# The first attention stage recut into eight rounds of 256 tokens by four key heads, with dense work of three token groups inside it

### What does this kernel compute?

```python
x = x + attn_a(layernorm(x))   # 32 query heads, 8 key heads, head size 8
x = x + ffn(layernorm(x))      # ternary weights, 640 hidden, squared relu
x = x + attn_b(layernorm(x))   # 16 query heads, 4 key heads, head size 16
x = x + ffn(layernorm(x))

# attn_a, for each of the 8 key heads (4 query heads share one), all softmaxes separate:
# 1. compressed: keys and values of 16-token blocks, pooled by a small MLP, plus one memory key
c_out = softmax(where(ck_last < n, q @ ck, NEG)) @ cv
# 2. fine: the 8 blocks with the largest mean compressed score, plus the own block, causal
sel_vals, sel_idx = top_k(softmax(csim.mean(over the 4 query heads)), 8)
f_out = softmax(rope(q) @ rope(k)[selected and own blocks]) @ v
# 3. window: own and previous 64-token window, at most 64 back
s_out = softmax(where(smask, rope(q) @ rope(k), NEG)) @ v
out = (g0 * c_out + g1 * f_out + g2 * s_out) @ w_out      # g = sigmoid(x @ w_gate + b)
```

### Which lines change?

Attention A is cut into 8 rounds: four quarters of the tokens (256 each) by two halves of the key heads (4 each). A round has four steps, one for each key head, of 6, 10, 14 or 18 score banks by its quarter, 384 in all as before. The matmuls for maxima write pairs of banks, so that VectorE reduces up to 1,024 columns at once (16 compressed, 32 window, 172 fine reductions). The score side has three banks in place of two, shared with all else that ScalarE reads; there is one accumulator bank in place of two, and the value matmuls come in groups of three or four banks. The causal mask of the scores leaves TensorE: GpSimd clears the triangle in the probabilities (96 operations). The query operands of a round are loaded for four heads and 256 tokens; window keys get a buffer of their own, filled from the keys in SBUF. The dense work of the token groups 0 to 2 (two tiles each), and the making of the ternary weights, run inside attention A, on GpSimd in part (root and squares); the dense stage keeps the last group of two tiles. The select of tiles for attention B no longer waits for a part of that stage.

The diff, cut:

```diff
--- before.py
+++ after.py
...
-R_MAX, R_BLK = 48, 64
-Q_PARTS, K_PARTS = (0, 1, 2, 0, 1, 0), (0, 0, 0, 1, 1, 2)
+R_BLK, R_MAX, R_ALL = 48, 112, 114
+Q_ROWS, K_PARTS = ((0, 3), (3, 2), (5, 1)), (0, 0, 0, 1, 1, 2)
 PAD, VW, VB = WIN, 32, DA + 1
-NBUF = 3
+ROUNDS, SLOTS, SPAN = 8, 4, 256
+NBQ, NBC, NBW, NBV = 2, 4, 3, 3
+WKEYS = PAD + SPAN
+def round_of(r):
+    return r // 2, SLOTS * (r % 2)
...
+def load_compressed(eng, S, A, r):
+    for row, n in Q_ROWS:
+        eng.dma_start(A["Qc"][r % NBC][DA * row:DA * (row + n)].rearrange("r u g t -> r (u g t)"),
+                      S["qd"][r % 2, r // 2, 0:n].rearrange("s d x -> (s d) x")).then_inc(A["s_lc"][r % NBC], 16)
+def load_queries(eng, S, A, r, half):
+    lo, size = 2 * half, 2 * GA * SPAN
+    for row, n in Q_ROWS:
+        src = S["qd"][r % 2, r // 2, 3:3 + n, :, size * half:size * half + size].rearrange("s d x -> (s d) x")
+        eng.dma_start(A["Q"][r % NBQ][DA * row:DA * (row + n), :, lo:lo + 2].rearrange("r z u g t -> r z (u g t)"),
+                      src.unsqueeze(1).broadcast_to([DA * n, 2, size])).then_inc(A["s_lq"][r % NBQ][half], 16)
...
+def load_window_keys(eng, A, r):
+    T, u0 = round_of(r)
+    lo = PAD if T == 0 else 0
+    for z in range(2):
+        eng.dma_start(A["KW"][r % NBW][0:R_BLK, :, z, lo:WKEYS],
+                      A["K"][0:R_BLK, u0:u0 + SLOTS, SPAN * T - PAD + lo:SPAN * T + SPAN]).then_inc(A["s_lw"][r % NBW], 16)
...
-A_BANKS = [(T, kind, i) for T in range(4)
-           for kind, i in [("c", 0), ("w", 2 * T), ("w", 2 * T + 1)]
-           + [("f", 2 * kt + gp) for kt in range(2 * T + 1) for gp in range(2)] + [("h", 2 * T + 1)]]
-NBANK = len(A_BANKS)
...
+def step_banks(T):
+    return ([("f", 2 * T, 0), ("f", 2 * T, 1), ("h", 2 * T + 1, 0), ("c", 0, 0), ("w", 0, 0), ("w", 1, 0)]
+            + [("f", kt, gp) for kt in range(2 * T) for gp in range(2)])
+def step_groups(T):
+    return [(0, 3), (3, 6)] + [(6 + 4 * i, 10 + 4 * i) for i in range(T)]
+NTRI = 3
+STEPS = [(r, j) for r in range(ROUNDS) for j in range(SLOTS)]
+STEP_AT = [sum(6 + 4 * (q // 2) for q, _ in STEPS[:n]) for n in range(len(STEPS) + 1)]
+NEXP = STEP_AT[-1]
+def fine_items(T):
+    if T == 0:
+        return [(u, 1, 0, GA, 1) for u in range(SLOTS)] + [(u, 0, 0, GA, 2) for u in (0, 2)]
+    if T == 1:
+        return [(u, t, g, 2, 1) for u in range(SLOTS) for t in (2, 3) for g in (0, 2)]
+    return [(u, t, g, 1, 1) for u in range(SLOTS) for t in (2 * T, 2 * T + 1) for g in range(GA)]
+SEL_STEPS = (["mem", "imax", "chi", "clo", "esum", "thr"] + [f"top{t}" for t in range(8)] + ["above", "kept", "sought"]
+             + [f"rep{t}" for t in range(8)] + ["sel"])
+SEL_COST = {"esum": 0.65, "above": 0.15, "kept": 0.15, "sought": 0.15, "sel": 0.4}
+LAG, LAG_TRI, COLS_AT, OUT_AT, AHEAD = 3, 4, 0.3, 3.4, 9
+ROWS_USED = ("rcp",)
 OUT_POOL = ("wgt", "prod", "add", "sum")
-TOTAL_AT = 14
-TURN_AT, TURN_APART, AHEAD, AHEAD_FIRST = 18, 7, 9, 5
-EARLY = 3
-def ring_round(r):
+DENSE_IN = {2: 0, 4: 1, 7: 2}
+def round_work(r):
     v, w = r + 1, r + 2
-    compressed = [(0.65, "comp", w, c) for c in range(4)] + [(1.7, "imp", w, 0)] if w < UA else []
-    if r == -2:
-        return compressed
-    windows = [(0.62 + 0.16 * SEL_PACE[1 + i], "win", v, i) for i in range(QT)] if v < UA else []
-    if r == -1:
-        out = (windows[:EARLY] + [(0, "turn bias", v, 0), (0, "turn max1", v, 0)] + windows[EARLY:] + compressed)
+    seq = []
+    wins = [(1.25, "win", v, i) for i in range(SLOTS)] if v < ROUNDS else []
+    if w < ROUNDS:
+        seq += wins[:2] + [(1.25, "comp", w, 0), (1.25, "comp", w, 1), (1.5, "imp", w, 0)] + wins[2:]
     else:
-        out = compressed + windows
-    if v < UA:
-        for i, (_, _, ng, _, n) in enumerate(A_FINE):
-            steps = sum(SEL_PACE[1 + QT + i:2 + QT + i])
-            out.append((0.125 + ng * n / 960 + 0.16 * steps + (0.6 if i == len(A_FINE) - 1 else 0), "fine", v, i))
-            if i == TURN_AT and w < UA:
-                out.append((0, "turn bias", w, 0))
-            if i == TURN_AT + TURN_APART and w < UA:
-                out.append((0, "turn max1", w, 0))
+        seq += wins
+    if v < ROUNDS:
+        seq += [(0.15 + n * ng * P * (t + 1) / 960.0, "fine", v, i)
+                for i, (u, t, g, ng, n) in enumerate(fine_items(v // 2))]
+    return seq
...
+    for r in range(ROUNDS):
+        lo = STEP_AT[SLOTS * r] - (AHEAD if r else 0)
+        hi = STEP_AT[SLOTS * (r + 1)] - AHEAD
+        seq = round_work(r)
+        after = sum(1 for e in seq[seq.index(next(e for e in seq if e[1] == "imp")):]) if r + 2 < ROUNDS else 0
+        seq = with_selection(seq, r + 2, max(2, -(-26 * 10 // (6 * after)))) if after else seq
+        total, done = sum(e[0] for e in seq) or 1.0, 0.0
+        for cost, tag, v, i in seq:
+            at = max(lo + (hi - lo) * done / total, STEP_AT[SLOTS * r] + 6 if r and (tag, i) == ("win", 2) else at)
+            put(at, tag, v, i)
+            if tag == "select":
+                plan += [(at + 3, "turn bias", v, 0), (at + 3.1, "turn max1", v, 0)]
+            done += cost
+            if tag == "fine" and i == len(fine_items(v // 2)) - 1:
+                plan += [(hi, "split", v, 0), (hi + 1.5, "turn max2", v, 0)]
+    for n, (r, j) in enumerate(STEPS):
+        last = STEP_AT[n + 1] - 1
+        T = r // 2
+        for k in range(6 + 4 * T):
+            plan.append((STEP_AT[n] + k, "score", n, k))
+            if k < NTRI:
+                plan.append((STEP_AT[n] + k + 0.9, "tri", n, k))
+        for g, (_, hi) in enumerate(step_groups(T)):
+            plan.append((STEP_AT[n] + hi - 1 + (LAG_TRI if g == 0 else LAG) + 0.2, "values", n, g))
+        plan.append((last + LAG + COLS_AT, "cols", n, 0))
+        plan.append((last + LAG + OUT_AT, "out", n, 0))
+        plan.append((last + LAG + OUT_AT + 2.5, "rcp", n, 0))
+        plan.append((last + LAG + OUT_AT + 2.6, "weigh", n, 0))
+        if n:
+            plan.append((STEP_AT[n] - 5, "fill", n, 0))
+        else:
+            plan.append((-150, "fill", n, 0))
+    for r, m in DENSE_IN.items():
+        base = STEP_AT[SLOTS * r] + 16
+        for d, tag in ((0, "datt"), (3.5, "dproj"), (4.5, "dstat"), (7, "dvar"), (8, "dpow"), (12, "dnorm"),
+                       (13.5, "drows"), (17.5, "dhid0"), (20.5, "dhid1"), (23.5, "dhid2"),
+                       (18.9, "dsq0"), (21.9, "dsq1"), (24.9, "dsq2"), (28.5, "dlayer")):
+            plan.append((base + d, tag, m, 0))
+    t = STEP_AT[SLOTS]
+    for d, tag in ((0, "tabs"), (6, "tsum"), (10, "total"), (14, "tcut0"), (20, "tcut1")):
+        plan.append((t + d, tag, 0, 0))
...
+        NP = 8
         probs = m.sb("A_probs", [P, NP, GRP])
...
+                    if r + 2 < ROUNDS:
+                        sp.wait_ge(s_pv, STEP_AT[n + 2])
+                        load_queries(sp, S, A, r + 2, 0)
+                        bias_rows(r + 2, 0)
+                        comp_max_rows(r + 2)
+                    if r + 1 < ROUNDS:
+                        max_rows(r + 1)
+                    if r + 2 < ROUNDS:
+                        sp.wait_ge(s_pv, STEP_AT[n + 4])
+                        load_queries(sp, S, A, r + 2, 1)
+                        bias_rows(r + 2, 1)
...
+                def into_act(e):
+                    wait(te, s_ar, a_at[e] - 3)
+                    return act_slot(e)
+                def into_dve(e):
+                    wait(te, s_dr, d_at[e] - 2)
+                    return dve_slot(e)
...
                     elif kind == "f":
-                        kt, gp = i // 2, i % 2
-                        last = nc.tensor.matmul(out, K[p][:, 0, PAD + P * kt:PAD + P * kt + P],
-                                                Q[p][:, 0, 2 * gp:2 * gp + 2, 2 * P * T:2 * P * (T + 1)],
-                                                start=True, stop=True, skip_group_check=True)
-                        if kt == 2 * T:
-                            o = out.rearrange("p (g q) -> p g q", g=2)[:, :, 0:P]
-                            last = nc.tensor.matmul(o, identb[:], caus_k[:].unsqueeze(1).broadcast_to([P, 2, P]),
-                                                    start=False, stop=True, skip_group_check=True)
+                        last = add(out, K[0:R_ALL, u0 + j, P * i:P * i + P], q[0:R_ALL, 0, j, 2 * gp:2 * gp + 2, :], True)
                     else:
-                        nc.tensor.matmul(out, K[p][:, 0, PAD + P * i:PAD + P * i + P],
-                                         Q[p][:, 0, :, P * i:P * i + P], start=True, stop=True, skip_group_check=True)
-                        last = nc.tensor.matmul(out.rearrange("p (g q) -> p g q", g=GA), identb[:],
-                                                caus_k[:].unsqueeze(1).broadcast_to([P, GA, P]), start=False, stop=True,
-                                                skip_group_check=True)
+                        last = add(out, K[0:R_ALL, u0 + j, P * i:P * i + P], q[0:R_ALL, 0, j, :, P:2 * P], True)
```

(169 more changed lines are left out.)

1150 lines of the change are left out of this document (572 added, 578 removed).

### What does the profiler show before the change?

The page is one execution under the profiler, slowest core; times in us unless marked ns, Lnnn a source line. Parts: engine busy times, 40 slices in busy tenths (PEclk is TensorE's granted clock), DMA queues, the critical chain, the costliest instruction groups (busy, mean ns, idle before and its releaser), DMA issues. The chain is left out here.

```text
span 846.7 us, 19762 instructions; the slowest of 8 cores (838.9 to 846.7 us)
## 1 busy us (share of the span) xinstructions
PE 691.9 (82%) x6504; PEld 348.2 (41%) x6504; DVE 512.5 (61%) x1142; ACT 393.4 (46%) x715; POOL 112.4 (13%) x216
## 2 busy tenths in 40 slices
PE   2971567998988979899879999978956589998757
PEld 2431423434433434344334443336833344453246
DVE  3575798766766757677557676305454687774042
ACT  1233301554655646556445667852214035666611
POOL 2055720100201102002011010210100000000000
PEclk9875557889999989999889999989978679999979
DMA  7645241311213143122031000008002200300000
GB/s 175 132 124 144 64 72 36 47 43 30 43 36 55 29 134 55 46 32 52 24 54 27 5 2 4 2 16 172 1 0 57 72 27 2 87 1 3 1 0 26
DMA packets 27945, 40.88 MB, mean 48 GB/s; under 512 B 9881, under 2 KB 20473, under 8 KB 26265
## 3 DMA queue, kind: packets, MB, share of 16 engines
q1 hardware_dynamic: 27785, 39.59, 21.4%
q0 software_dynamic: 64, 0.03, 0.0%
HBM read 29.14 MB, written 5.77 MB: 41 GB/s over the span
## 5 line engine op out<-in xcount | busy, mean ns | idle before, releaser
L1078 ACT ACTIVATE A_probs<-A_psum 128x512 f32<-128x512 f32 x384 | 222.8, 596 | 166.3 <-PE A_psum L985 87.6
L1160 DVE TENSOR_REDUCE A_max<-A_psum 128x1 f32<-128x512 f32 (+3 forms) x304 | 189.9, 655 | 69.4 <-PE A_psum L911 46.6
L906 PE MATMUL A_psum<-K,Q 128*128 128x512 bf16 (+3 forms) x384 | 115.8, 352 | 9.6 <-DVE A_max L1160 8.3
L985 PE MATMUL A_psum<-Q,K 128*128 128x512 bf16 x256 | 101.4, 401 | 0.9
L2234 DVE TENSOR_REDUCE B_max<-B_psum 128x1 f32<-128x512 f32 x128 | 81.0, 684 | 22.5 <-PE B_psum L2082 21.4
L2216 ACT ACTIVATE B_probs<-B_psum 128x512 f32<-128x512 f32 x128 | 72.1, 596 | 43.6 <-PE B_psum L2082 42.8
L1024 PE MATMUL A_psum<-A_probs,Vf 128*32 128x256 f32 x1024 | 86.5, 411 | 0.0
L906 PEld LDWEIGHTS A_psum<-K,Q 128*128 128x128 bf16 x384 | 33.2, 100 | 78.4 <-issue 66.3
L2082 PE MATMUL B_psum<-B_Kb,B_Q 128*128 128x512 bf16 (+3 forms) x128 | 47.1, 368 | 12.6 <-PEq L1727 10.6
L1156 DVE TENSOR_REDUCE A_max<-A_psum 128x4 f32<-128x512 f32 x64 | 42.8, 685 | 15.4 <-PE A_psum L896 15.0
L911 PE MATMUL A_psum<-A_causal_q,A_identb 128*128 128x128 bf16 (+2 forms) x176 | 45.5, 258 | 3.1 <-issue 3.1
(11 more groups left out here) (283 smaller groups left out, 1111.0 us busy)
## 6 DMA issues: line engine op xcount, KB each, us to landing
Q<-qd SPq DMA_DIRECT2D x48, 128.0 KB
Q<-A_biasT SPq DMA_DIRECT2D x8, 512.0 KB, 4.5
qd<-p_split SPq DMA_DIRECT2D x4, 768.0 KB, 4.7
B_Dk<-in_b_dk SPq DMA_DIRECT2D x8, 384.0 KB
K<-kd SPq DMA_DIRECT2D x48, 48.0 KB
Qc<-qd SPq DMA_DIRECT2D x8, 192.0 KB
X<-in_x SPq DMA_DIRECT2D x4, 256.0 KB, 4.8
rope_q<-in_rope_q SPq DMA_DIRECT2D x1, 1024.0 KB, 13.1
```

The lines of the kernel that those rows point to most:

```text
L906: last = nc.tensor.matmul(o[:, g, :], Q[p][:, 0, g0 + g, P * t:P * t + P], K[p][:, 0, PAD + lo:PAD + lo + n], start=(g == 0), stop=True, s ...
L985: last = nc.tensor.matmul(out, K[p][:, 0, PAD + P * kt:PAD + P * kt + P], Q[p][:, 0, 2 * gp:2 * gp + 2, 2 * P * T:2 * P * (T + 1)], start= ...
L1078: nc.scalar.activation(probs[:, k % NP, :], psum[:, SCORE_BANK + k % 2, :], ACT.Exp, scale=SCALE_A).then_inc(s_p, 1)
L1160: op = nc.vector.reduce_max(dst, src[:, 0:ng * n].rearrange("p (g k) -> p g k", g=ng), AX)
```

### How fast was the old version?

| what | value |
|---|---|
| three runs | 842.39, 845.75, 845.1 us; median 845.1 |
| profiled execution, span of the slowest core | 846.7 us (cores 838.9 to 846.7) |
| busy TensorE / VectorE / ScalarE / GpSimd | 691.9 (82%) / 512.5 (61%) / 393.4 (46%) / 112.4 us (13%) |
| mean granted TensorE clock of that core | 0.883 |
| exponentials of attention A | 384 of 128x512, 596 ns each, 222.8 us busy |
| DMA | 40.88 MB in 27945 packets |

### Did it help?

The edit cost 4.0% of the run time.

The kernel after the change took 878.31 us (median of four runs, 872.79 to 881.81) beside 845.42 us before: a ratio of 1.0395, 95% interval 1.0344 to 1.0445, so slower by 33 us. The profiled execution spans 876.0 us on its slowest core; the one before 846.7.

What follows compares the result with a forecast made beforehand. The prediction took TensorE as the limit inside the rounds of attention A. From 845 us it took 18 for the lead and 29 for the dense tail and added 10 for the body: 808 us, range 778 to 845.

Steps and rivals of the forecast that it cites:

- the step on the body: Between first and last exponential of attention A, 416 us: masks out, dense matmuls in, partly absorbed by idle time; net +10 us.
- The stretch ahead of the first exponential: First window matmul to first exponential, 57 us: fewer fine reductions needed, six of double width in place of 38; 18 us less.
- The dense tail: Last exponential to the last layer's matmuls, 59 us: only one group of two tiles remains, about 30 us; 29 us less.
- masks out (-15): In the body: score masks leave TensorE, 30.4 us busy, of which half was counted because they overlap neighbours.
- three groups of dense work in (+36): In the body: three quarters of the dense matmuls move in, about 12 us a group, so 36 us more.
- some 11 us of the dense work taken in by TensorE's idle time: In the body: idle time, some 45 us in all, takes part of the added matmuls; TensorE waits less often.
- loads and a short score side in the early rounds: Early rounds of attention A: maxima and loads have little score work to hide behind; a doubt without a size.
- The way to slower that was named: In the body: values wait for GpSimd triangles and one accumulator, 2 us in each of 32 steps, 872 us; slower 0.12.

Runs made afterwards that it cites:

- the new order: The changed kernel with only the order of its streamed maxima altered, compressed maxima first, then windows and fine maxima by head pairs: 808.9 us, ratio 0.9625.

### Why was the prediction wrong?

The prediction said 808 us: 18 us less ahead of the first exponential of attention A, 29 less behind the last, 10 more between them (the body). Measured were 878 us beside 845. What failed is the step on the body: its matmuls were reckoned about right, its waits and its clock were not.

**Main cause.** In the change as made, the streamed maxima (matmuls and reductions that find the row maxima of later rounds) are badly placed among the score banks, in two ways. First, TensorE stopped eight times, 35.5 us in all, for query loads that could start only when an earlier round had released its half of a buffer. Without the loads of rounds 2 to 7 (which then work on old queries), in the same order, the kernel took 842.3 us, a ratio to the kernel before of 1.0055 in place of 1.0395: 29 us. Second, the plan held one window item back to the sixth bank of each round and with it everything behind it, so that up to eight items of maxima came in a row. Even without the stops ScalarE then got no score bank for up to 11.2 us, while TensorE ran at VectorE's pace and its clock fell to half. Taking away this hold as well gave 805.3 us, ratio 0.9644: another 35 us. Each of these two figures is uncertain by some 6 us, as the intervals of the ratios are about 0.005 to either side. With the same instructions merely in a better order, all loads kept, the ratio was 0.9625, which recovers 65 us; so it was the places of the maxima and not the traffic of the loads.

**The stretch ahead of the first exponential, minus 18: about right.** The first exponential came at 130.7 us in place of 144.4, 14 us earlier. The first round needs six fine reductions of double width, as the prediction reckoned. From the first window matmul to the first exponential VectorE's busy time fell from 47.9 to 27.9 us, but the stretch only from 57 to 45; no run shows what holds the rest. Of the 25.4 us that the prediction read as the 38 fine reductions of a whole head, at most 23.1 are theirs.

**The dense tail, minus 29: right.** From the last exponential to the last layer's matmuls pass 32.6 us in place of 59.2, 27 less.

**The body, plus 10: this step failed.** It took 485 us in place of 416, plus 69. The prediction added up matmuls: masks out (-15), three groups of dense work in (+36), and some 11 us of the dense work taken in by TensorE's idle time. The first two were near. The masks were worth 12 us of busy time (402 us, and 414 with them back). The dense work was 10.6 us a group in place of the 12 taken. What the prediction sized wrongly was waiting, and with it the clock. It took 45 us of idle time from one stretch of the kernel before, whose whole body has 32, and expected three score banks, pairs and grouped values to let TensorE wait less. Idle time rose from 32 to 83 us, and busy time by 18 us while the clock fell from 0.94 to 0.90.

With the maxima in the better order the body took 415 us: 376 us busy at a clock of 0.98, 8 less than before the change though dense work is included, and 39 us idle. So the waits fell to near those of before, not below them. The ratio of 0.9625 is 814 us on the 845 of before, near the 808 that the prediction had for the change as made, but partly by luck: 14 and 27 us less in place of 18 and 29, and 1 us less in the body in place of 10 more, at a clock that the prediction did not reckon with.

The prediction had the number of query buffers (two) and the line with the sixth bank before it, in the diff. It named loads and a short score side in the early rounds as a doubt and gave it no price. Two readings would have shown where it comes from: the load of round r+2 waits for values of round r, and its first user stands next in TensorE's order; and a running maximum in a plan moves all that follows, not one item.

**The way to slower that was named was not the one taken.** The prediction gave 872 us for values waiting on GpSimd's triangles and on the one accumulator. The time came near, the cause did not. TensorE shows no stop put down to the triangles in the body, and with the masks back on TensorE and no triangles the kernel was not faster (883 us; ratio 1.0532 against 1.0395, with intervals that just meet). The one accumulator was not tried by itself.

**Moving the dense work brought nothing.** It was the largest gain in the prediction's list, and its price stood in the next term, less what TensorE's idle time was to take in. With the better order the kernel took 808.9 us with the work inside and 807.9 us with it behind, ratios 0.9625 and 0.9628: the body grew by 31 us and the part behind shrank by 27. TensorE was idle for 39 us of the body with the dense work in it and for 40 without: the added matmuls filled none of the gaps, they made the body longer.

**The clock.** In the change as made, the granted clock is 0.50 for four microseconds behind the longest stop, 6.35 us. Behind seven of the eight stops (3.0 to 6.35 us) the next two to three microseconds are at 0.50; behind the shortest, 2.0 us, they are at 0.96. The Trainium skill, "TensorE: Matmul & The Clock Gate", in "HAM oscillation — how this bites in real kernels", tells of a kernel whose waits for DMA between bursts of matmuls throw it to half rate each time; this trace agrees for those seven. In the microseconds before them the clock was 1.00 six times and 0.61 once. A heap of maxima does the same without a stop. In the kernel without the query loads the clock over the heap is 0.81, then 0.54, then 0.50, with no gap of TensorE above 1.43 us. In the change as made, the same heap comes behind a stop of 3.0 us and stays at 0.50 for eleven microseconds, with TensorE busy for 7.9 of them. The next section of that page of the Trainium skill, "A second HAM failure mode: psum-queue depth-cycling", tells of a kernel that swings between the two levels by small idle times between groups of matmuls while banks are cycled; the heap, on two pairs of banks, fits it. Over the body, the better order brought the clock from 0.90 to 0.98 and the busy time of the same matmuls from 402 to 376 us. These are 27 of the 70 us by which it shortened the body; the other 43 are idle time.

### What carries over to other kernels?

When work is cut finer, look for each load at what frees its buffer and at what stands next in the consuming engine's order: if that is the load's first user, the engine stops until the transfer is done, here for 2 to 6 us each time, and behind seven of the eight stops the clock was at half. In a plan made of positions, a floor on one item that is carried as a running maximum moves all later items into a heap; move the item in the order instead, and count how much of one kind lies between two items of the other. Work moved into a stage that its busiest engine paces can be paid there in full, as here, even where that engine shows idle time: compare the idle time with and without the work before counting on the gaps.

### What did the runs show of the hardware?

- A VectorE maximum over 1,024 columns of two PSUM banks takes 1,219 ns on the mean (kernel after), one over 512 columns 683 ns (kernel before): two in one instruction save 0.15 us.
- GpSimd clears the causal triangle in 128x256 probabilities in 410 ns and in 128x512 in 634; all 96 take 46.5 us, and the longest stop of TensorE put down to one of them in any of these bodies is 2.4 us, once, in the kernel with the new order.
- TensorE's clock fell to its lower level without a stop: in a heap of maxima paced by VectorE it went from 0.81 to 0.54 over eleven microseconds, in which TensorE was busy for 7.2 and had no gap above 1.43 us, and it was 0.50 in the next three microseconds, in which TensorE was busy throughout.
- With the maxima heaped and the stops for the loads, the same matmuls of the body took 402 us of busy time at a granted clock of 0.90, well spread 376 at 0.98.
